# Two layer normalisations moved to per-tile statistics and ScalarE, in a graph network on one core

### What is the reference?

```python
# x: (100000, 64) f32; src, dst: (50000,) int32, dst sorted; edge_attr: (50000, 64)
def layernorm(x, eps=1e-5):
    m, v = mean(x, -1), var(x, -1)
    return (x - m) / sqrt(v + eps)

def gcn(v, W, b):                           # one hop over the graph
    return segment_sum((v @ W)[src], dst, 100000) + b

h = maximum(layernorm(x), 0)
x = x + gcn(relu(gcn(h, W1, b1)), W2, b2)

h = maximum(layernorm(x), 0)
e = edge_attr @ W_e + b_e
m = concat([h[dst], h[src], e]) @ W_pre + b_pre
agg = concat([mean, min, max, std of m over the edges of each dst])
out = concat([agg, agg * log_deg / avg_log, agg * avg_log / log_deg])
x = x + (concat([h, out]) @ W_post + b_post) @ W_lin + b_lin
```

### What does the change do?

VectorE's row sums, centring, sums of squares and scaling, each over all the rows of a step, are replaced by one `bn_stats` and one `bn_aggr` per tile (eight tiles in the first and third stage, four in the second), a reciprocal and a column of shifts (minus mean times reciprocal). ScalarE drops its square over the step and instead normalises tile by tile: one Relu activation of 128x64 with a scale and a shift column each. In the first two stages ScalarE now calls, within a step, the evacuation of the dense transposes, then the normalisation, the square root, and last the evacuation of the hop rows, which stood before the evacuation of the transposes. The buffers are renamed to fit. One batch of end rows (the last, two groups, eight gathers) moves from "after" to "between"; buffers of end rows now go by position in the order of gathering. The source gathers wait for the buffer's normalised rows where they waited for the centred ones.

```diff
-BETWEEN = (EB - 6, EB - 5)
-AFTER = (EB - 4, EB - 3, EB - 1)
+EARLY = EB - 6
+BETWEEN = (EB - 6, EB - 5, EB - 1)
+AFTER = (EB - 4, EB - 3)
 STARTING = EB - 2
-EARLY = EB - 6
+TURN = (*range(EARLY), *BETWEEN, *AFTER, STARTING)
...
+def ends_before(n):
+
+    at = TURN.index(n)
+    return sum(groups_in(TURN[t]) * TILES for t in range(at % 3, at, 3))
...
-                m = groups_in(n) * TILES
-                hold(xd_gathered[n % 3], 256 * (n // 3) + 16 * m)
-                sp.dma_start(xdst_d[n * P:(n + 1) * P, 0:m * D], flat(xdrow[n % 3][:, 0:m, :])).then_inc(
-                    xd_stored[n % 3], 16)
+                m, k = groups_in(n) * TILES, TURN.index(n) % 3
+                hold(xd_gathered[k], 16 * (ends_before(n) + m))
+                sp.dma_start(xdst_d[n * P:(n + 1) * P, 0:m * D], flat(xdrow[k][:, 0:m, :])).then_inc(xd_stored[k], 16)
...
             def ends(n):
-                need(pool, xd_stored[n % 3], 16 * (n // 3))
+                at = TURN.index(n)
+                need(pool, xd_stored[at % 3], 16 * (at // 3))
...
-                    gather(xdrow[n % 3][:, t, :], x, index, xd_gathered[n % 3])
+                    gather(xdrow[at % 3][:, t, :], x, index, xd_gathered[at % 3])
...
-                    pool.wait_ge(rows_read, BATCH * (b - XS_N) + q + 1)
+                    pool.wait_ge(h_ready, BATCH * (b - XS_N) + q + 1)
...
-            def square(I):
-                lo = 0 if I < G else TILES
-                act.wait_ge(rows_read, I + 1)
-                need(act, sumsq_ready, I - 1)
-                A(sq[I % 2][:, lo:, :], xc[I % 2][:, lo:, :], ACT.Square).then_inc(squared, 1)
-
             def root(I):
                 lo = 0 if I < G else TILES
-                act.wait_ge(sumsq_ready, I + 1)
-                A(st[I % 2][:, 2, lo:], st[I % 2][:, 1, lo:], ACT.Sqrt, bias=eps_col[:, :], scale=1.0 / D).then_inc(
-                    std_ready, 1)
+                act.wait_ge(moments_ready, I + 1)
+                A(std[I % 2][:, lo:], mv[I % 2][:, lo:, 1], ACT.Sqrt, bias=eps_col[:, :]).then_inc(std_ready, 1)
+
+            def normal(I):
+                lo = 0 if I < G else TILES
+                act.wait_ge(recips, I + 1)
+                need(act, transposed, I - 1)
+                for t in range(lo, 2 * TILES):
+                    ins = A(h8[I % 2][:, t, :], tile_rows(I, t), ACT.Relu, bias=shift[I % 2][:, t:t + 1],
+                            scale=rstd[I % 2][:, t:t + 1])
+                ins.then_inc(h_ready, 1)
 
...
             for I in range(STEPS + 3):
-                if I < STEPS:
-                    square(I)
-                if 3 <= I < STEPS + 3:
+                if I == G + 2:
                     hop_rows(I - 3)
                 if 2 <= I < STEPS + 2:
                     evacuate(I - 2)
+                if 1 <= I <= STEPS:
+                    normal(I - 1)
                 if I < STEPS:
                     root(I)
-
-            def square3(i):
-                act.wait_ge(rows_read3, i + 1)
-                need(act, sumsq_ready3, i - 1)
-                A(sq3[i % 2][:, :, :], xc3[i % 2][:, :, :], ACT.Square).then_inc(squared3, 1)
+                if 3 <= I and I != G + 2:
+                    hop_rows(I - 3)
 
             def root3(i):
-                act.wait_ge(sumsq_ready3, i + 1)
-                A(st3[i % 2][:, 2, :], st3[i % 2][:, 1, :], ACT.Sqrt, bias=eps_col[:, :], scale=1.0 / D).then_inc(
-                    std_ready3, 1)
+                act.wait_ge(moments_ready3, i + 1)
+                A(std3[i % 2][:, :], mv3[i % 2][:, :, 1], ACT.Sqrt, bias=eps_col[:, :]).then_inc(std_ready3, 1)
+
+            def normal3(i):
+                b, q = divmod(i, BATCH)
+                act.wait_ge(recips3, i + 1)
+                need(act, catT_done, i - 2 * BATCH + 1)
+                need(act, hdT_done, i - 1)
+                for t in range(2 * TILES):
+                    to = cat[b % 2][:, q * TILES + t, 0:D] if t < TILES else hd[i % 2][:, t - TILES, :]
+                    ins = A(to, x2[i % X2_N][:, t, :], ACT.Relu, bias=shift3[i % 2][:, t:t + 1],
+                            scale=rstd3[i % 2][:, t:t + 1])
+                ins.then_inc(h_ready3, 1)
 
...
-                if i < G:
-                    square3(i)
+                if 1 <= i <= G:
+                    normal3(i - 1)
...
-            def row_sums(I):
+            def halves(I):
+
+                lo = 0 if I < G else TILES
                 bq, q = edge_batch(I)
                 if I < G:
                     dve.wait_ge(xs_gathered[bq % XS_N][q], 64 * (bq // XS_N + 1))
-                    V.tensor_reduce(st[I % 2][:, 0, 0:TILES], source_rows(I)[:, :, 0:D], AX, ALU.add)
+                    V.tensor_copy(slots_i[:, I, :].rearrange("p (k o) -> p k o", o=1), source_rows(I)[:, :, D:W])
                 dve.wait_ge(biased, I + 1)
-                V.tensor_reduce(st[I % 2][:, 0, TILES:], node_part(XD, I), AX, ALU.add).then_inc(means, 1)
-
-            def centred(I):
-                dve.wait_ge(means, I + 1)
-                need(dve, squared, I - 1)
-                if I < G:
-                    V.tensor_copy(slots_i[:, I, :].rearrange("p (k o) -> p k o", o=1), source_rows(I)[:, :, D:W])
-                    V.scalar_tensor_tensor(xc[I % 2][:, 0:TILES, :], wide(st[I % 2][:, 0, 0:TILES], TILES), -1.0 / D,
-                                           source_rows(I)[:, :, 0:D], ALU.mult, ALU.add)
-                V.scalar_tensor_tensor(xc[I % 2][:, TILES:, :], wide(st[I % 2][:, 0, TILES:], TILES), -1.0 / D,
-                                       node_part(XD, I), ALU.mult, ALU.add).then_inc(rows_read, 1)
+                for t in range(lo, 2 * TILES):
+                    ins = V.bn_stats(parts[I % 2][:, t, :], tile_rows(I, t))
+                ins.then_inc(halves_ready, 1)
+
+            def moments(I):
+                lo = 0 if I < G else TILES
+                dve.wait_ge(halves_ready, I + 1)
+                for t in range(lo, 2 * TILES):
+                    ins = V.bn_aggr(mv[I % 2][:, t, :], parts[I % 2][:, t, :])
+                ins.then_inc(moments_ready, 1)
 
             def inverse(I):
                 lo = 0 if I < G else TILES
                 dve.wait_ge(std_ready, I + 1)
-                V.reciprocal(st[I % 2][:, 3, lo:], st[I % 2][:, 2, lo:]).then_inc(recips, 1)
-
-            def normal(I):
-                lo = 0 if I < G else TILES
-                dve.wait_ge(recips, I + 1)
-                need(dve, transposed, I - 1)
-                V.scalar_tensor_tensor(h8[I % 2][:, lo:, :], xc[I % 2][:, lo:, :], 0.0,
-                                       wide(st[I % 2][:, 3, lo:], 2 * TILES - lo), ALU.max, ALU.mult).then_inc(h_ready, 1)
+                need(dve, h_ready, I - 1)
+                V.reciprocal(rstd[I % 2][:, lo:], std[I % 2][:, lo:]).then_inc(inverted, 1)
+                dve.wait_ge(inverted, I + 1)
+                V.scalar_tensor_tensor(shift[I % 2][:, lo:], mv[I % 2][:, lo:, 0], -1.0, rstd[I % 2][:, lo:], ALU.mult,
+                                       ALU.mult).then_inc(recips, 1)
 
...
-            def sums_of_squares(I):
-                lo = 0 if I < G else TILES
-                dve.wait_ge(squared, I + 1)
-                V.tensor_reduce(st[I % 2][:, 1, lo:], sq[I % 2][:, lo:, :], AX, ALU.add).then_inc(sumsq_ready, 1)
-
             bias(0)
             for I in range(STEPS + 3):
-                if I < STEPS:
-                    row_sums(I)
                 if 1 <= I <= STEPS:
                     inverse(I - 1)
                 if I + 1 < STEPS:
                     bias(I + 1)
                 if I < STEPS:
-                    centred(I)
-                if 1 <= I <= STEPS:
-                    normal(I - 1)
-                if 2 <= I < STEPS + 2:
+                    halves(I)
+                if 2 <= I < STEPS + 2 and I != G + 2:
+                    scan(I - 2)
+                if I < STEPS:
+                    moments(I)
+                if I == G + 2:
                     scan(I - 2)
                 if I >= 3:
                     node_results(I - 3)
-                if I < STEPS:
-                    sums_of_squares(I)
 
...
-            def row_sums3(i):
+            def halves3(i):
                 dve.wait_ge(summed, i + 1)
-                V.tensor_reduce(st3[i % 2][:, 0, :], x2[i % X2_N][:, :, :], AX, ALU.add).then_inc(means3, 1)
-
-            def centred3(i):
-                dve.wait_ge(means3, i + 1)
-                need(dve, squared3, i - 1)
-                V.scalar_tensor_tensor(xc3[i % 2][:, :, :], wide(st3[i % 2][:, 0, :], 2 * TILES), -1.0 / D,
-                                       x2[i % X2_N][:, :, :], ALU.mult, ALU.add).then_inc(rows_read3, 1)
-
-            def sums_of_squares3(i):
-                dve.wait_ge(squared3, i + 1)
-                V.tensor_reduce(st3[i % 2][:, 1, :], sq3[i % 2][:, :, :], AX, ALU.add).then_inc(sumsq_ready3, 1)
+                for t in range(2 * TILES):
```

(74 more changed lines are left out.)

### Where does the old version spend its time?

One profiled execution on the slowest core, in us unless ns is written; L12 is line 12 of the kernel. 1 busy time (PEld: TensorE's weight loads), 2 busy tenths in 40 slices (PEclk: granted clock), 3 DMA queues, 4 the chain that ended last, 5 costly groups with the idle time before them and its releaser, 6 DMA issues.

```text
span 2656.6 us, 32546 instructions
## 1 busy us (share of the span) xinstructions
PE 2007.2 (76%) x8910; PEld 1534.5 (58%) x8910; DVE 1849.8 (70%) x4674; ACT 798.6 (30%) x2005; POOL 1974.9 (74%) x1969
## 2 busy tenths in 40 slices
PE   3997106888888858857888846888888888798886
PEld 1221105666666646646666634666767767676675
DVE  5998307878888846636666637777778778777774
ACT  0000412222222212212222214444444444444442
POOL 7777777777777777777766727777777777777775
PEclk9998555555555555555555557899999989999898
DMA  7312974444444445899945325444343444434320
GB/s 139 122 53 95 392 303 117 131 124 132 131 131 131 133 115 99 138 129 112 116 107 107 99 67 96 125 101 109 84 110 78 111 95 102 110 79 110 78 39 15
DMA packets 234254, 309.95 MB, mean 117 GB/s; under 512 B 118646, under 2 KB 161821, under 8 KB 234076
## 3 DMA queue, kind: packets, MB, share of 16 engines
q1 hardware_dynamic: 134144, 194.46, 22.2%
q0 software_dynamic: 62720, 61.82, 20.1%
q10 hardware_dynamic: 37212, 51.61, 5.7%
HBM read 194.23 MB, written 116.23 MB: 117 GB/s over the span
## 4 chain that ended last, share of the span: by engine, by line
POOL 47%; PE 18%; issue 18%; DVE 9%; DMA 4%; ACTq 1%; ACT 1%; POOLq 1%; SPq 0%; DVEq 0%
POOL XS L527 17%; POOL Y L527 14%; POOL out_dram L531 14%; PE ps L615 13%; DVE hot_hi L1000 5%; PE ps L698 4%; DVE hot_lo L999 2%; POOL xdrow L527 2%; DMA xl<-in_x_dram 2%; PE ps L700 1%; DMA xaug_d<-xa 1%; ACTq L831 1%; ACT xa L814 1%; DMA ei<-in_src_dram 1%; DMA xdst_d<-xdrow 0%
## 5 line engine op out<-in xcount | busy, mean ns | idle before, releaser
L527 POOL DMA_INDIRECT XS<-xaug_d,src_i x392 | 422.3, 1077 | 124.5 <-issue 124.5
L531 POOL DMA_INDIRECT out_dram<-xdrow,sidx_i x392 | 400.7, 1022 | 127.9 <-issue 117.7
L527 POOL DMA_INDIRECT XS<-hop,slots_i x392 | 378.5, 966 | 137.2 <-issue 109.4
L527 POOL DMA_INDIRECT Y<-hop,slots_i x392 | 388.8, 992 | 119.5 <-issue 119.5
L527 POOL DMA_INDIRECT xdrow<-in_x_dram,dst_i x360 | 351.7, 977 | 151.5 <-issue 109.1
L615 PE MATMUL ps<-w,S 65*128 65x64 f32 x1568 | 382.4, 423 | 27.0 <-DVE S L1180 27.0
L615 PEld LDWEIGHTS ps<-w,S 65*128 65x128 f32 x1568 | 385.5, 330 | 27.8 <-DVE S L1180 27.6
L1180 DVE TENSOR_TENSOR_SCAN S<-kp,S,ps 64x512 f32<-64x512 bf16 x194 | 246.0, 1268 | 90.3 <-issue 59.3
L615 PE MATMUL ps<-f_xn,r 128*128 128x192 f32 x784 | 258.9, 412 | 4.0 <-DVE t L1297 3.3
L615 PE MATMUL ps<-w_pair,dT 128*128 128x128 f32 x784 | 239.5, 461 | 0.0
L698 PE MATMUL ps<-ident,h 128*64 128x128 f32 x392 | 101.2, 413 | 180.8 <-issue 148.3
(11 more groups left out here) (229 smaller groups left out, 4037.6 us busy)
## 6 DMA issues: line engine op xcount, KB each, us to landing
xaug_d<-xa ACTq DMA_DIRECT2D x48, 520.0 KB, 10.3
XD<-in_x_dram SPq DMA_DIRECT2D x48, 512.0 KB, 5.7
hop<-zb SPq DMA_DIRECT2D x48, 512.0 KB, 3.4
out_dram<-XD SPq DMA_DIRECT2D x48, 512.0 KB, 6.4
masks<-masks_d SPq DMA_DIRECT2D x24, 1024.0 KB, 6.0
xl<-in_x_dram ACTq DMA_DIRECT2D x36, 512.0 KB, 8.8
xsrc_d<-XS SPq DMA_DIRECT2D x24, 520.0 KB, 6.1
XSb<-xsrc_d SPq DMA_DIRECT2D x24, 520.0 KB, 3.9
```

Of the source, the lines that this page charges most:

```text
L527: pool.indirect_dma_start(dest, None, table, bass.IndirectOffsetOnAxis(ap=index.bitcast(U32), axis=0)).then_inc(done, 16)
L531: pool.indirect_dma_start(table, bass.IndirectOffsetOnAxis(ap=index.bitcast(U32), axis=0), source, None, bounds_check=N - 1, oob_is_err=Fa ...
```

### How long did it take before?

| | |
|---|---|
| median of three runs | 2658.18 us (2636.72 to 2662.37) |
| profiled execution, its own time | 2659.04 us |
| its span in the trace | 2656.6 us |
| busy, share of the span | PE 76%, GpSimd (POOL) 74%, VectorE (DVE) 70%, ScalarE (ACT) 30% |
| chain that ended last | POOL 47%, PE 18%, issue 18%, DVE 9% |

### Did it help?

Faster: a run takes 4.5% less time than it did.

The kernel after takes 2529.59 us (median of four runs, 2529.13 to 2535.15), the kernel before on the same chips 2653.57 us (2636.72 to 2662.37): a ratio of 0.9545, with a 95% interval of 0.9493 to 0.9597, 124 us less. The profiled execution took 2529.16 us.

A forecast was written before the change was run, and what follows sets the result against it. The prediction took GpSimd to bound the first and third stages and TensorE the second; 2658 - 62 (second stage) - 15 (shorter gathers) = 2581 us, with 2535 to 2618 to hold it 8 times in 10.

The forecast's parts named there:

- bounds the first and third stage: First and third stages: GpSimd sets the pace, hardly waiting for anybody; only the length of a gather can move there.
- the gap in TensorE's step: Second stage: a 0.90 us gap in a 5.57 us step closes with hop rows last, giving about 4.7 to 4.8 us.
- The 62 us forecast between the first and the third stage: Second stage and end rows: the third stage's gathers start near 1527 us instead of 1589, 62 us earlier.
- GpSimd's wait of 42 us for a stored buffer of end rows: End of second stage: the 42 us wait and the eight gathers behind it are gone, because that batch was moved.
- the term of 15 us for shorter gathers: First stage, 392 gathers: less stretching by VectorE's traffic saves 15 of a possible 43 us, as bn_stats is traffic too.
- the third stage keeps its pace: Third stage: it keeps its pace, and so does its tail; no gain counted.
- The way to a slower kernel: First stage: VectorE's step grows from 4.5 to about 6.5 us, costing 98 us, 2694 in all; slower by over 1%: 0.05.

### Why was the prediction wrong: right about the second stage, wrong about the gathers?

The main cause of the gain has two halves. ScalarE's new order (hop rows evacuated last in a step), with the moved batch of end rows, makes the second stage GpSimd's instead of TensorE's: put into the old kernel alone, these two edits brought it from 2654.54 to 2592.78 us, 62 us. The new normalisation takes away VectorE instructions with two inputs in SBUF, which held up GpSimd's gathers: source gathers fell from 1.077 to 0.955 us and the first and third stages by 48.1 and 21.7 us, 70 us together. In the old first stage 89 of 392 gathers took over 1.0 us, and each ended 0.81 to 0.83 us after the end of such an instruction; in the new one 29 did, all behind the one that was kept, the addition of the bias. Three two-input instructions per step put back into the new kernel, idle, made it 78 us slower than three one-input ones of the same length there (2634.32 against 2556.18 us).

- That GpSimd, which issues every gather and scatter, bounds the first and third stage was right: it waited there for other engines 14.6 us in all after the change (3.7, 10.3 and 0.6), and the five parts of its timeline became 130.0 us shorter in all, where the span lost 129.4.
- That the gap in TensorE's step came from ScalarE evacuating the hop rows first was right: without it the step was 4.49 us (4.7 to 4.8 forecast, 5.57 before), and GpSimd's four hop gathers set the pace with 498.2 / 98 = 5.08 us (5.06 forecast).
- The 62 us forecast between the first and the third stage were right: 60.2 us in the traces. The third stage's first gather starts at 1481.2 us, and not at 1527, because the first stage ended 48 us earlier. One reason given was too strong: the forecast put the end of GpSimd's wait of 42 us for a stored buffer of end rows down to the moved batch, but with that batch alone moved back in the new kernel the wait was 6.8 us, and the time, 2535.41 us, not clearly longer; with the new order alone in the old kernel it was 17.7 us.
- What failed is the term of 15 us for shorter gathers. The forecast held that VectorE's traffic stretches a gather and that bn_stats is traffic too, and so counted 15 of 43 us in the first stage. But it is not traffic as such that stretches a gather: in the old first stage the gathers with a two-input VectorE instruction running 0.2 us after their start took 1.431 us, all others 0.946. bn_stats and bn_aggr read one tensor; with them the gathers took 0.955 us, and the term is 48 us. Idle one-input instructions of the removed ones' length left the first stage at 504.6 us, near the 494.6 without them and far from the 542.7 before; and the 10 us between fell on gathers that started under the addition of the bias, with its two inputs.
- That the third stage keeps its pace, a term of nothing, failed in the same way: its old instructions with two inputs stretched gathers there as well (gathers went from 0.992 to 0.976 us, scatters from 1.022 to 0.989), and it became 21.7 us shorter. With 70 us for 15, the sum is 2658 - 60 - 70 = 2528 us, where 2529.59 was measured and 2581 predicted.
- The way to a slower kernel, VectorE's sixteen small instructions at 0.271 us each lengthening its step beyond GpSimd's, did not come (its terms, 4.5 - 2.5 + 4.3, give a step of 6.3 us and not 6.5, and so a cost of 78 us and not 98). The instructions cost VectorE less: four bn_stats run in 0.60 us and eight bn_aggr in 0.61, and VectorE's busy time in the first stage fell from 432.96 us in 537 to 371.27 us in 493.
- The parts do not simply add. The new normalisation alone, with ScalarE's old order and the batch in its old place, gained 34 us (2632.24 against 2666.43) instead of 70: TensorE's old gap made its step 5.46 us, longer than the 5.06 us of the four shorter gathers, and GpSimd then waited for TensorE.

The Trainium skill, "SBUF — State Buffer", section "Who interferes with whom", says that a VectorE instruction with two SBUF inputs contends with a GpSimd instruction that reads SBUF, and that one with at most one SBUF input, outside the modes that use both ports, does not. The trace agrees with both: 1.431 against 0.946 us, and a gather of 0.94 us under 1.32 us of tensor_reduce. The gathers read their indices from SBUF. The same section reports that tensor_tensor did not stall a transfer issued by GpSimd. For these indexed ones it did: with the idle one-input instructions, 93 gathers that started under the addition of the bias, a tensor_tensor with two SBUF inputs, took 1.098 us on average; in the old kernel one gather beside that addition and the three instructions after it took 2.63. Here the measurement decides.

### What carries over to other kernels?

When GpSimd issues gathers without a pause, look at VectorE's instructions beside the long ones: those with two inputs in SBUF cost GpSimd time though VectorE itself has room, and statistics with one input, with the scaling done on ScalarE, give it back. An engine that shows a small gap in each step, with no named releaser, may be waiting for the second of two evacuations queued on another engine; order them by who is waited for next. Two such limits that lie close together (TensorE's 5.46 us per step and GpSimd's 542.7 / 98 = 5.54 in the old first stage) have to be moved together, or the second one takes part of the gain (here the normalisation alone gave 34 us of 70).

### What did the runs show of the hardware that was not expected?

- Every source gather over 1.0 us in the first stage ended 0.81 to 0.83 us after the end of a VectorE instruction with two SBUF inputs: 89 of 89 in the old kernel, 29 of 29 in the new one, 93 of 93 and 96 of 96 with idle one-input and two-input instructions added. Not every gather beside such an instruction is held: with the two-input ones added, 95 source gathers had the addition of the bias running 0.2 us after their start (begun between 0.03 us before it and 0.12 us after it) and took 0.944 us. Which moment decides stays open.
- Where VectorE and GpSimd have nearly the same period they fall into step, and the same added instructions cost 7 us more than one-input ones in one stage and 70 us more in another.
- Another wait stands in the second stage. In the kernel after, one scan stands for 40.56 us for its keep mask (the mask that restarts the sum), whose load is queued on SyncE behind the first loads of the third stage. The kernel before has such a wait too, of 31.72 us, for which the profile names no releaser:

```profile
1120.26 0.60 DVE L1169 BATCH_NORM_STATS2 parts<-XD 128x6 f32<-128x64 f32 x4
1161.42 1.27 DVE L1195 TENSOR_TENSOR_SCAN S<-kp,S,ps 64x512 f32<-64x512 bf16 x1 [40.56 <-DMA kp<-masks_d]
```

  All such waits for keep masks come to 84.7 us after the change. GpSimd, up to twelve groups ahead, waited only 7.5 us for TensorE in that stage, so it hardly reaches the end. That the queue's order causes it was read from the timeline and not tried.
